# Attention and feed-forward sandwich on one core: preparation of x in five steps, more x buffers, weight tiles one per unit, a place of its own for a pair's first product

## The chip, the cores and the metric

One Trainium2 chip, one core. The metric is the device time of one execution in microseconds (us); the median of several runs counts. "Faster" and "slower" mean a difference of more than 0.2%.

## The reference, cut to what matters

Two batches of 2048 rows of 1024 float32 values pass through two residual blocks:

```python
def attn(x, gamma):                       # on the normalized x
    energy = einsum('bit,bjt->bij', x, x)
    attention = softmax(max(energy) - energy)
    return gamma * einsum('bij,bjt->bit', attention, x) + x
def ffn(x, weight, bias, lora_A, lora_B, starts):
    y = einsum('bsd,od->bso', x, weight) + bias
    ...                                   # an adapter of rank 16, chosen by batch, is added
x = x + layernorm(attn(layernorm(x), gamma))
x = x + layernorm(ffn(layernorm(x), ...))
```

## The kernel before, in words

Each batch has 16 row tiles t of 128 rows. Every float32 operand of a product is split into two float16 parts, a high part and the rest, and a product takes three float16 matmuls (`product`, line 594). A batch passes through three stages: energy, attention, feed-forward (`ffn`).

**Energy.** The energy matrix is symmetric, so only blocks on and under the diagonal are multiplied. A unit u = (j, c) multiplies row tile j with up to four row tiles 4c to 4c+3; there are 40 units, U0 to U39, of 1 to 4 blocks. U0 to U23 take j = 0 to 11 in order, U24 to U39 take j = 12 to 15 for each c. After a unit, VectorE (DVE) copies it out with its row minimum (`keep_unit`, line 772), TensorE (PE) turns the blocks of the unit before (`turn_unit`, line 616) into the one bank 3, ScalarE (ACT) copies those out (`copy_turned`, line 1034) and DVE takes their minimum (line 780). SyncE (SP) stores both to memory. PE turns a unit only when the turned blocks before it have been copied out, and each engine works its list strictly in order.

**Preparation of x.** Before row tile t can be used, it is loaded (SP, line 380), measured (DVE, `row_stats`, line 727), its scale is worked out in five small instructions (GpSimd, called POOL, `small_x`, lines 1178 to 1189), it is normalized (ACT, line 998), its high part taken (ACT, line 1011), its rest taken (DVE, `low_x`, line 742), and both are turned by two DMA transposes (SP, `turn_x`, line 394). For every pair of tiles POOL also forms sums and differences for a fast matrix product (`sums_x`, four instructions, lines 1196 to 1201), which are split by ACT (lines 1016 and 1017), POOL (line 1206) and DVE (line 747). All this is one step T(t) of each engine, in which tile t is finished and tile t+2 begun. Four x buffers (`xbuf`) are reused in turn, so the load of t+2 waits until the sums of tile t-2 are split.

**Order.** A list `order[b]`, written once and walked by all five engines, says after which unit each step stands. For batch 0, T0 to T5 stand before U0, and the others after chosen units; a step A (line 413 and following) loads and splits the adapter, and eight steps W(0) to W(7) prepare the weight tiles. They stand after U5, U7, two after U9, two after U11, two after U14. For W of batch 0, PE turns the tile (line 632), ACT copies it (line 1117), PE multiplies the adapter (line 594), DVE adds (line 811), ACT takes the high part (line 1121), POOL the rest (line 1281), SP stores. In batch 1 turning and copying fall away. The adapter's matrix B (`b_raw`, line 519) is loaded once, at the start, in three transfers of short pieces.

**Attention** goes in eight pairs of row tiles. A pair has seven products k = 0 to 6 (`attend`), each of 24 matmuls of 512 columns, into three banks used in turn. ACT copies product 0 out (`evacuate_first`, line 1064) into the left half of the pair's first row buffer `c_rows(2*pp)[:, 0:512]`; DVE adds product 1 and then product 2 to it (`evacuate`, lines 833 and 835), and the others follow (lines 838 to 847). The row buffer holds the pair before until its residual is formed (DVE, line 869), so the copy waits for that residual. On DVE the residuals of the pair before stand at k = 0 and k = 1, `evacuate` of product 1 at k = 2, the subtraction of the row minimum for the next pair (line 818) behind it. ACT's exponentials (line 1045), row sums (line 1070) and high parts (line 1058) and POOL's sums (lines 1233 to 1246) follow from that subtraction.

**Feed-forward** has 16 row tiles, 48 matmuls each; DVE adds the bias and measures (lines 893, 727), POOL and ACT finish the tile. In batch 0, beside its tiles 4 to 9, the steps T0 to T5 of batch 1 are done.

## Time and profile before

| | us |
|---|---|
| median of 3 runs (1669.32 to 1671.09) | 1670.95 |
| the profiled execution, its own time | 1669.45 |
| its span, first to last instruction | 1667.7 |
| PE busy | 1405.6 (84%) |
| DVE, POOL, ACT busy | 867.8, 684.9, 525.9 |

The profile's busy times are averages over the six stages; where PE stood still is read from its waits and its timeline. The profiled execution lies 1.5 us under the median and 1.75 us over its span.

### The profile page before, as it was taken

The numbers are of one execution on the slowest core, as the hardware profiler recorded it, in microseconds if no ns is written. First come the engines' busy times: TensorE is split into PE (matmuls) and PEld (weight loads), VectorE is DVE, ScalarE is ACT, GpSimd is POOL, SyncE is SP. The second block draws the span as 40 slices with busy tenths as digits, with TensorE's granted clock in tenths as the row PEclk, the third lists the DMA queues.
The fourth block names the chain that finished last, engine by engine and source line by source line (L and its number), as shares of the span: only waits on it lengthen the run. The fifth ranks groups of instructions, "written<-read, shape, count | busy, mean of one in ns | idle before, by whom it ended". The sixth has DMA issues, their size and how long they took to land.

```text
span 1667.7 us, 18165 instructions
## 1 busy us (share of the span) xinstructions
PE 1405.6 (84%) x6880; PEld 680.2 (41%) x6880; DVE 867.8 (52%) x1220; ACT 525.9 (32%) x532; POOL 684.9 (41%) x696
## 2 busy tenths in 40 slices
PE   2376969999898988996696677999989998989997
PEld 1153535544343433442244334455434443434443
DVE  4442333367777765554334423333777777654333
ACT  4242321243333333143223212212333333332332
POOL 6443130345555551355433432313455555513333
PEclk8686989999999999997897779899999999999999
DMA  6565443444444446585645644444444444465663
GB/s 143 138 182 187 160 130 121 155 159 152 151 152 152 152 151 196 132 202 137 140 127 132 161 147 127 124 135 131 159 152 152 152 151 152 151 202 130 159 154 114
DMA packets 287543, 250.31 MB, mean 150 GB/s; under 512 B 145280, under 2 KB 248704, under 8 KB 282848
## 3 DMA queue, kind: packets, MB, share of 16 engines
q1 hardware_dynamic: 287456, 249.15, 50.7%
q8 instruction: 55, 0.90, 0.2%
q14 instruction: 32, 0.26, 0.1%
HBM read 135.86 MB, written 79.69 MB: 129 GB/s over the span
## 4 chain that ended last, share of the span: by engine, by line
PE 22%; DVE 11%; POOL 6%; ACT 5%; DMA 3%; issue 3%; SPq 1%; ACTq 0%; POOLq 0%; DVEq 0%
PE banks L594 21%; DVE bn L727 3%; DMA smem<-in_L_attn_x 2%; ACT smem L1070 2%; POOL xmem L1234 1%; DVE xmem L859 1%; DVE smem L869 1%; DVE coef L854 1%; POOL xmem L1240 1%; POOL xmem L1233 1%; DVE xmem L823 1%; DVE xmem L818 1%; ACT xmem L1045 1%; PE banks L616 1%; ACT xmem L1058 1%
## 5 line engine op out<-in xcount | busy, mean ns | idle before, releaser
L594 PE MATMUL banks<-vmem,xmem 128*128 128x512 f16 x2688 | 610.1, 390 | 53.4 <-ACT xmem L1064 53.4
L594 PE MATMUL banks<-xmem 128*128 128x512 f16 (+4 forms) x2400 | 440.0, 346 | 53.4 <-DVE vmem L811 38.5
L594 PEld LDWEIGHTS banks<-vmem,xmem 128*128 128x128 f16 x2688 | 268.0, 100 | 389.2 <-issue 93.6
L594 PE MATMUL banks<-xmem,vmem 128*128 128x512 f16 x1440 | 322.3, 387 | 37.8 <-DVE vmem L893 33.1
L594 PEld LDWEIGHTS banks<-xmem 128*128 128x128 f16 (+1 forms) x2400 | 226.1, 104 | 246.3 <-issue 43.0
L594 PEld LDWEIGHTS banks<-xmem,vmem 128*128 128x128 f16 x1440 | 142.6, 99 | 217.2 <-issue 49.0
L823 DVE TENSOR_TENSOR xmem<-xmem 128x1024 f16<-128x1024 f32 x112 | 157.0, 1402 | 140.6 <-ACT xmem L1058 140.6
L1058 ACT ACTIVATE xmem<-xmem 128x1024 f16<-128x1024 f32 x112 | 116.4, 1047 | 167.0 <-POOL xmem L1240 112.2
L727 DVE BATCH_NORM_STATS2 bn<-smem 128x6 f32<-128x512 f32 x128 | 82.3, 685 | 127.9 <-DMA smem<-in_L_attn_x 126.5
L1034 ACT ACTIVATE smem<-banks 128x512 f32<-128x512 f32 (+3 forms) x72 | 37.7, 523 | 306.7 <-PE banks L616 306.6
L772 DVE TENSOR_SCALAR_CACHE_REDUCE smem<-banks 128x512 f32<-128x512 f32 (+2 forms) x80 | 48.3, 607 | 159.4 <-PE banks L594 159.0
L616 PE MATMUL banks<-ident,smem 128*128 128x128 f32 x240 | 41.9, 293 | 102.8 <-DVE smem L772 90.5
L1273 POOL TENSOR_TENSOR vmem<-vmem 128x1024 f32<-128x1024 f32 x29 | 68.3, 2356 | 119.5 <-ACT vmem L1097 119.5
L1224 POOL TENSOR_TENSOR xmem<-xmem,mb 128x2048 f32<-128x2048 f32 x16 | 78.2, 4887 | 83.2 <-DMA xmem<-e_mem 69.9
L879 DVE TENSOR_TENSOR vmem<-vmem 128x1024 f16<-128x1024 f32 x30 | 36.5, 1218 | 139.7 <-ACT vmem L1093 139.6
L1084 ACT ACTIVATE vmem<-vmem,x_nb,x_r 128x1024 f32<-128x1024 f32 x30 | 37.2, 1239 | 198.1 <-DMA vmem<-x_mem 198.1
L1045 ACT ACTIVATE xmem<-xmem,ln 128x2048 f32<-128x2048 f32 x32 | 63.9, 1996 | 71.3 <-DVE xmem L818 66.6
L616 PEld LDWEIGHTS banks<-ident,smem 128*128 128x128 f32 x240 | 31.3, 150 | 116.9 <-DVE smem L772 99.8
L1206 POOL TENSOR_TENSOR vmem<-smem,vmem 128x1024 f16<-128x1024 f32 x16 | 35.2, 2202 | 105.7 <-ACT vmem L1016 105.7
L1246 POOL TENSOR_TENSOR xmem<-xmem 128x1024 f32<-128x1024 f32 x16 | 37.6, 2347 | 84.4 <-DVE xmem L823 84.4
L1233 POOL TENSOR_TENSOR xmem<-xmem 128x1024 f32<-128x1024 f32 x16 | 37.6, 2351 | 80.6 <-ACT xmem L1045 49.1
L1252 POOL TENSOR_TENSOR veps<-mv,x_ee 128x1 f32<-128x1 f32 x32 | 18.8, 587 | 118.6 <-DVE mv L730 118.6
(94 smaller groups left out, 1317.1 us busy)
## 6 DMA issues: line engine op xcount, KB each, us to landing
smem<-in_L_attn_x SPq DMA_DIRECT2D x64, 512.0 KB, 4.6
xmem<-e_mem SPq DMA_DIRECT2D x32, 1024.0 KB, 7.9
smem<-e_mem SPq DMA_DIRECT2D x32, 1024.0 KB, 6.0
e_mem<-smem SPq DMA_DIRECT2D x104, 256.0 KB, 2.6
x_mem<-smem SPq DMA_DIRECT2D x32, 512.0 KB, 2.9
out_x<-vmem SPq DMA_DIRECT2D x32, 512.0 KB, 5.0
vmem<-x_mem SPq DMA_DIRECT2D x30, 512.0 KB, 4.1
xmem<-w_mem SPq DMA_DIRECT2D x4, 2048.0 KB, 9.9
```

The source lines that it names most:

```text
L594: mm = nc.tensor.matmul(ps, left[u], right_[v], start=first and n == 0, stop=last and n == 2)
L616: tr = nc.tensor.transpose(bank(3)[:, i * P:(i + 1) * P], estage[ub % 3][:, i * P:(i + 1) * P], ident[:, :])
L727: one = nc.vector.bn_stats(bn[:, kind, c, :], rows[:, c * BANK:(c + 1) * BANK])
L772: nc.vector.tensor_scalar(estage[ub % 3][:, 0:n * P], bank(ub % 3)[:, 0:n * P], 1.0, None, ALU.mult, ALU.min, accum_out=emin[:, j, 3 - c:4 ...
L823: nc.vector.tensor_tensor(both[:, 1, :, :], left_factor(n), both[:, 0, :, :], ALU.subtract).then_inc(l_done, 1)
L1034: nc.scalar.activation(tstage[v % 2][:, 0:n * P], bank(3)[:, 0:n * P], ACT.Copy).then_inc(et_kept, 1)
L1045: nc.scalar.activation(strip(pp, i), strip(pp, i), ACT.Exp, bias=ln14[:, 0:1], scale=-1.0 / (XS * XS)).then_inc(exp_done, 1)
L1058: nc.scalar.activation(both[:, 0, :, :], left_factor(n), ACT.Copy).then_inc(h_done, 1)
L1224: nc.gpsimd.tensor_tensor(rows, rows, mb[:, 1:2, :].to_broadcast([P, NT, P]), ALU.subtract).then_inc(sub_second, 1)
L1233: nc.gpsimd.tensor_tensor(s1(pp), a_block(pp, 1, 0), a_block(pp, 1, 1), ALU.add).then_inc(sum_done, 1)
L1246: nc.gpsimd.tensor_tensor(a_block(pp, 0, 1), a_block(pp, 0, 1), a_block(pp, 0, 0), ALU.subtract).then_inc(sum_done, 1)
L1273: nc.gpsimd.tensor_tensor(f_y(t), f_x1(t), f_y(t), ALU.add).then_inc(out_ready, 1)
```

## The change

The step T is cut into five kinds, each with its own place in the list: L (load), X (measure, scale, normalize, high part), Y (rest, transposes), S (POOL's sums), H (split of the sums). Z0 is the store of the last weight tile. A tile's kinds stand a unit or more apart. Batch 0 gets eight x buffers instead of four until tile 8 is loaded; the second four lie in space that later holds the split tiles 8 to 11. The weight steps stand one per unit. The loads of `b_raw` go from the start into step A, and A from U3 to U4 (batch 0) or U5 (batch 1). Beside the feed-forward of batch 0 the steps are spread over tiles 3 to 15. Product 0 of a pair gets a place of its own, `t1`, and is copied at k = 1 instead of k = 2.

```diff
-    order = [[("T", t) for t in range(6)], []]
+    steps["start"] = "X0 X1 X2 Y0 X3 Y1 X4 Y2".split()
+    steps["u0"] = {0: "X5 Y3", 1: "Y4", 2: "S0 Y5", 3: "H0 S1 X6", 4: "L8 L9 X7 Y6 A0 S2", 5: "Y7 H1", 6: "L10 L11 W0 H2", 7: "W1 X8",
+                   8: "W2 X9 Y8", 9: "W3 Y9 S3", 10: "W4 H3", 11: "W5 X10", 12: "W6 X11 Y10 S4", 13: "W7 Y11 H4 L12 L13", 14: "S5",
+                   15: "H5 L14 L15 Z0", 16: "X12", 17: "X13 Y12", 18: "Y13", 19: "X14 S6", 20: "X15 Y14", 21: "Y15 H6", 22: "S7", 23: "H7"}
+    steps["u1"] = {4: "X6", 5: "X7 Y6 A0", 6: "W0 Y7", 7: "W1 S3 X8", 8: "W2 H3 X9 Y8 L10 L11", 9: "W3 Y9", 10: "W4 S4 X10", 11: "W5 H4 X11 Y10",
+                   12: "W6 Y11 L12 L13", 13: "W7 S5", 14: "H5", 15: "L14 L15 Z0", 16: "X12", 17: "X13 Y12", 18: "Y13 S6", 19: "X14", 20: "X15 Y14",
+                   21: "Y15 H6", 22: "S7", 23: "H7"}
+    steps["f"] = {3: "L0 L1 L2 L3", 4: "X0", 5: "X1 Y0", 6: "X2 Y1", 7: "X3 Y2 S0", 8: "Y3 H0", 9: "S1 L4 L5", 10: "X4 H1", 11: "X5 Y4 L6 L7",
+                  12: "Y5", 13: "S2", 14: "H2", 15: "L8 L9"}
...
+        def x_rows(b, t):
+            if b == 0 and 4 <= t < 8:
+                return as32(vmem[:, t // 2 + 2, t % 2 * 2048:t % 2 * 2048 + 2048])
+            return xbuf[t % 4]
...
+        def t1(pp):
+            return as32(xm(pp // NP, 60, 2))
...
             def load_x(b, t):
                 g = b * NT + t
-                if t >= 4:
-                    sp.wait_ge(th_done, g - 3)
-                    sp.wait_ge(tle_done, g // 2 - 1)
-                    sp.wait_ge(tlo_done, g // 2 - 1)
+                if t >= (4 if b else 8):
+                    old = g - (8 if b == 0 and t < 12 else 4)
+                    sp.wait_ge(th_done, old + 1)
+                    sp.wait_ge(tle_done, old // 2 + 1)
+                    sp.wait_ge(tlo_done, old // 2 + 1)
...
-            for t in range(4):
+            for t in range(8):
                 load_x(0, t)
...
-            for a in range(NA):
-                sp.dma_start(b_raw[:, :, a * R:(a + 1) * R], ...).then_inc(b_dma, DMA)
...
                     if kind == "A":
+                        if b == 0:
+                            for a in range(NA):
+                                sp.dma_start(b_raw[:, :, a * R:(a + 1) * R], ...).then_inc(b_dma, DMA)
                         load_adapter(b)
...
-            def step_t(b, t):                      # DVE; ACT, POOL and SP likewise
...
+            def step(b, kind, n):
+                if kind == "X":
+                    stats_x(b, n)
+                if kind == "Y":
+                    low_x(b, n)
+                if kind == "H":
+                    low_sums_odd(b, n)
...
                 if k == 1:
                     dve.wait_ge(evac_act, pp + 1)
-                    nc.vector.tensor_tensor(first[:, hi], ps, first[:, lo], ALU.add).then_inc(evac_dve, 1)
+                    nc.vector.tensor_tensor(first[:, hi], ps, t1(pp), ALU.add).then_inc(evac_dve, 1)
                 if k == 2:
-                    nc.vector.tensor_tensor(first[:, lo], ps, first[:, lo], ALU.add).then_inc(evac_dve, 1)
+                    nc.vector.tensor_tensor(first[:, lo], ps, t1(pp), ALU.add).then_inc(evac_dve, 1)
...
+                if b == 0 and t in (8, 10):        # ACT, high_x
+                    act.wait_ge(tle_done, t // 2 - 1)
+                    act.wait_ge(tlo_done, t // 2 - 1)
...
             def evacuate_first(pp):
                 act.wait_ge(pv_ps, 7 * pp + 1)
                 if pp:
-                    act.wait_ge(x1_done, 2 * pp)
-                nc.scalar.activation(c_rows(2 * pp)[:, 0:BANK], pv_bank(7 * pp), ACT.Copy).then_inc(evac_act, 1)
+                    act.wait_ge(evac_dve, 7 * pp - 5)
+                nc.scalar.activation(t1(pp), pv_bank(7 * pp), ACT.Copy).then_inc(evac_act, 1)
...
-                        if k == 2:
+                        if k == 1:
                             evacuate_first(pp)
...
-                    if b == 0 and 4 <= i < 10:
-                        step_t(1, i - 4)
+                    for kind, n in beside_feed[i] if b == 0 else ():
+                        step(1, kind, n)
```

## Rows read from the trace of the kernel before

**Rows 1.** Waits of PE over the span: total us, times, longest us
```profile
PE banks L616 <- DVE smem L772: 90.5, 8, 31.7
PE banks L594 <- ACT xmem L1064: 53.4, 14, 5.9
PE banks L594 <- DVE vmem L811: 38.5, 6, 11.4
PE banks L594 <- DVE vmem L893: 33.1, 5, 10.2
```
**Rows 2.** Stages: window, busy us of PE, PEld, DVE, ACT, POOL; PE clock, DMA
```profile
0.00:331.00 331.00, 230.88 (x1344) 132.30 (x1345) 127.10 (x225) 93.75 (x107) 117.77 (x142) 0.85 0.53 152
875.00:1157.00 282.00, 220.82 (x1279) 123.76 (x1277) 103.31 (x178) 68.78 (x83) 85.63 (x84) 0.86 0.48 139
1157.00:1489.00 332.00, 304.94 (x1361) 135.74 (x1359) 232.68 (x278) 121.82 (x119) 163.12 (x120) 0.95 0.48 158
```
**Rows 3.** PE in order of time, energy of batch 0: start, us, [idle before]
```profile
14.93 10.61 PE L594 MATMUL banks<-xmem 128*128 128x128 f16 x72 [14.93 <-DMA xmem<-vmem]
...
57.48 7.13 PE L594 MATMUL banks<-xmem 128*128 128x512 f16 x24
...
65.54 5.34 PE L594 MATMUL banks<-xmem 128*128 128x512 f16 x24
...
244.71 5.34 PE L594 MATMUL banks<-xmem 128*128 128x512 f16 x24
```
**Rows 4.** Instruction groups, energy of batch 0: count, busy us, mean ns, idle before
```profile
L747 DVE TENSOR_TENSOR vmem<-smem,vmem 128x1024 f16<-128x1024 f32 x8 | 18.3, 2288 | 10.9 <-ACT vmem L1017 10.9
L742 DVE TENSOR_TENSOR vmem<-smem,vmem 128x1024 f16<-128x1024 f32 x16 | 19.9, 1242 | 14.9 <-ACT vmem L1011 14.9
L998 ACT ACTIVATE smem<-smem,x_nb,x_r 128x1024 f32<-128x1024 f32 x16 | 19.7, 1231 | 15.4 <-POOL x_nb L1180 15.4
L1206 POOL TENSOR_TENSOR vmem<-smem,vmem 128x1024 f16<-128x1024 f32 x8 | 17.5, 2186 | 50.4 <-ACT vmem L1016 50.4
L1196 POOL TENSOR_TENSOR smem<-smem 128x512 f32<-128x512 f32 x8 | 10.1, 1263 | 27.6 <-DVE vmem L742 27.6
L1281 POOL TENSOR_TENSOR xmem<-vmem,xmem 128x1024 f16<-128x1024 f32 x4 | 8.5, 2128 | 5.6 <-ACT xmem L1121 5.6
```
**Rows 5.** DMA: SP issuing b_raw; issues with KB each and median us to landing
```profile
3.62 5.39 SPq L519 DMA_DIRECT2D b_raw<-in_L_ffn_lora_B x3
...
xmem<-vmem SPq DMA_TRANSPOSE x64, 3.2
...
b_raw<-in_L_ffn_lora_B SPq DMA_DIRECT2D x3, 64.0 KB, 5.7
```
**Rows 6.** Chain that ended last, attention of batch 1: one round
```profile
1255.61 2.21 DVE xmem L818
...
1298.14 2.21 DVE xmem L818
```
**Rows 7.** Attention in order of time, PE and DVE: start, us, [idle before]
```profile
1253.19 29.00 PE L594 MATMUL banks<-vmem,xmem 128*128 128x512 f16 x120 [5.92 <-ACT xmem L1064]
...
1253.83 0.65 DVE L833 TENSOR_TENSOR xmem<-banks,xmem 128x512 f32<-128x512 f32 x1
```
**Rows 8.** PE in order of time, feed-forward of batch 0, then of batch 1
```profile
663.10 10.52 PE L594 MATMUL banks<-xmem 128*128 128x512 f16 x48
...
820.20 54.65 PE L594 MATMUL banks<-xmem,vmem 128*128 128x512 f16 x240 [6.54 <-DVE vmem L893]
...
1489.00 10.52 PE L594 MATMUL banks<-xmem 128*128 128x512 f16 x48
...
1512.91 145.21 PE L594 MATMUL banks<-xmem,vmem 128*128 128x512 f16 x672 [3.02 <-DMA vmem<-vmem]
```
**Rows 9.** PE in order of time, energy of batch 1
```profile
957.96 10.47 PE L594 MATMUL banks<-xmem 48*128 48x128 f16 x48 [11.43 <-DVE vmem L811]
...
1070.08 5.34 PE L594 MATMUL banks<-xmem 128*128 128x512 f16 x24
```

More of the change, by code:

```diff
@@ L74, in turned_until, with named @@
         return sum(1 for w in turned if w <= u)
-    order = [[("T", t) for t in range(6)], []]
-    for b in range(NB):
-        for u, (j, c) in enumerate(units):
-            order[b].append(("U", u))
-            if j < 12 and c == j // 4:
-                if j == 3:
-                    order[b].append(("A", 0))
-                if 2 <= j <= 7:
-                    order[b].append(("T", j + 4))
-                if 4 <= j <= 8:
-                    order[b] += [("W", w) for w in ((0,), (1,), (2, 3), (4, 5), (6, 7))[j - 4]]
-                if 9 <= j <= 10:
-                    order[b] += [("T", 2 * j - 6), ("T", 2 * j - 5)]
-            order[b] += {25: [("T", NT)], 29: [("Q", 0)], 30: [("Q", 1)], 31: [("Q", 2)], 33: [("Q", 3)],
-                         36: [("Q", 4)], 37: [("Q", 5)], 38: [("Q", 6)]}.get(u, [])
+    steps = {name: [] for name in ("start", "f", "u0", "u1")}
+    steps["start"] = "X0 X1 X2 Y0 X3 Y1 X4 Y2".split()
[7 more added lines that the diff above has]
+                  12: "Y5", 13: "S2", 14: "H2", 15: "L8 L9"}
+    prepare = {29: "Q0", 30: "Q1", 31: "Q2", 33: "Q3", 36: "Q4", 37: "Q5", 38: "Q6"}
+    def named(text):
+        return [(one[0], int(one[1:])) for one in text.split()]
+    order = [named(" ".join(steps["start"])), []]
+    for b in range(NB):
+        for u in range(NU):
+            order[b] += [("U", u)] + named(steps[f"u{b}"].get(u, "")) + named(prepare.get(u, ""))
+    beside_feed = [named(steps["f"].get(i, "")) for i in range(NT)]
     with ExitStack() as ctx:
@@ L255, in f_bank @@
             return 4 + 2 * (g % 2) + c
-        x_dma = [sem(f"x_dma{n}") for n in range(4)]
+        x_dma = [sem(f"x_dma{n}") for n in range(8)]
         xt_dma = [sem(f"xt_dma{n}") for n in range(4)]
@@ L517, in _ @@
             sp.dma_start(gamma_b[:, :], gamma.rearrange("(a n) -> a n", a=1).to_broadcast([P, 1])).then_inc(const_dma, DMA)
-            for a in range(NA):
-                sp.dma_start(b_raw[:, :, a * R:(a + 1) * R], lora_b[a].rearrange("(t p) r -> p t r", p=P)).then_inc(b_dma, DMA)
             for b in range(NB):
                 for kind, n in order[b]:
-                    if kind == "T":
-                        if n == 12:
-                            store_split(b, NK - 1)
-                        step_t(b, n)
+                    step(b, kind, n)
                     if kind == "U":
@@ L529, in _ @@
                     if kind == "A":
+                        if b == 0:
+                            for a in range(NA):
+                                sp.dma_start(b_raw[:, :, a * R:(a + 1) * R], lora_b[a].rearrange("(t p) r -> p t r", p=P)).then_inc(b_dma, DMA)
                         load_adapter(b)
@@ L575, in _ @@
                         load_x1(f + i + 3)
-                    if b == 0 and i == 3:
-                        for t in range(4):
-                            load_x(1, t)
-                    if b == 0 and 4 <= i < 10:
-                        step_t(1, i - 4)
+                    for kind, n in beside_feed[i] if b == 0 else ():
+                        step(1, kind, n)
                     if i:
@@ L901, in _ @@
                 for kind, n in order[b]:
-                    if kind == "T":
-                        step_t(b, n)
+                    step(b, kind, n)
                     if kind == "U":
@@ L984, in _ @@
                         low_x2(f + i + 2)
-                    if b == 0 and 4 <= i < 10:
-                        step_t(1, i - 4)
+                    for kind, n in beside_feed[i] if b == 0 else ():
+                        step(1, kind, n)
                 measure_y(f + NT - 1)
@@ L997, in norm_x @@
                 act.wait_ge(x_small, g + 1)
-                nc.scalar.activation(xbuf[t % 4], xbuf[t % 4], ACT.Identity, bias=x_nb[:, t:t + 1], scale=x_r[:, t:t + 1]).then_inc(xs_done, 1)
+                nc.scalar.activation(x_rows(b, t), x_rows(b, t), ACT.Identity, bias=x_nb[:, t:t + 1], scale=x_r[:, t:t + 1]).then_inc(xs_done, 1)
             def high_x(b, t):
@@ L1159, in _ @@
                         norm_y(b * NT + i - 1)
-                    if b == 0 and 4 <= i < 10:
-                        step_t(1, i - 4)
+                    for kind, n in beside_feed[i] if b == 0 else ():
+                        step(1, kind, n)
                 norm_y(b * NT + NT - 1)
@@ L1310, in _ @@
                         finish_y(f + i - 1)
-                    if b == 0 and 4 <= i < 10:
-                        step_t(1, i - 4)
+                    for kind, n in beside_feed[i] if b == 0 else ():
+                        step(1, kind, n)
                 finish_y(f + NT - 1)
```

81 lines of the change are left out of this document (34 added, 47 removed).

## The prediction

> **What bounds the kernel now.** I read the waits of PE first. Four names hold 216 us of its idle time [rows 1]: DVE's `keep_unit` (L772) and DVE's weight addition (L811) in the energy stages, DVE's bias addition (L893) in the feed-forward of batch 0, ACT's copy of a pair's first product (L1064) in attention. None of these instructions is long; each is late because it stands in its engine's list behind something else that waits. The busy times by stage say the same: in the energy stages PE is busy 231 of 331 us and 221 of 282 us, at a mean clock of 0.85 and 0.86, while DVE and POOL work under 130 us each [rows 2]. So the energy stages are bound by order. Attention is different: there DVE alone works 233 of 332 us [rows 2], and the chain of waits runs through DVE, ACT and POOL. One round, from a subtraction on DVE (L818) to the next, takes 1298.14 - 1255.61 = 42.5 us [rows 6], and neither a matmul nor the copy L1064 stands in it. PE has about 36.6 us of matmuls in a pair, so it must idle near 6 us per pair whatever it waits for by name.
>
> **Part 1: own place for a pair's first product.** Removed: the copy's wait for the residual, so PE's wait at product 3, up to 5.9 us [rows 1, 7]. Added: nothing; the copy's 0.6 us moves up one product on an ACT that idles there. Late next is DVE's addition of product 1 (L833), behind the same residual: it ran at 1253.83 to 1254.48 [rows 7], and PE needs that bank for product 4. So PE gains product 3 (5.2 us of work done before the wait instead of after) and then stops for L833, 1254.5 instead of beginning product 3 at 1253.2 [rows 7]. That puts PE 5.2 - 1.3 = 3.9 us ahead once per batch, not once per pair, for the round of 42.5 us stays [rows 6]. At the end of the stage the first loads of the feed-forward wait for PE's product 5, so the lead is passed on. I take 3.7 us per batch, **-7.4 us**; the bounds are 0 and the whole 53.4 us [rows 1].
>
> **Part 2: feed-forward of batch 0.** Before, it lasts from 663.10 to 820.20 + 54.65 = 874.85, 211.8 us; that of batch 1, with no steps beside it, from 1489.00 to 1512.91 + 145.21 = 1658.12, 169.1 us [rows 8]. The steps cost 42.6 us. They cost it because measuring stood behind a load that had been issued a moment before, in front of DVE's bias addition. Now a load is issued one to five tiles ahead, and Y follows its X a tile later, so no step waits for another engine in the same tile. What remains fits: a tile has 10.4 us of PE; ACT gets 2.3 us more for an X (1.2 of them L998 [rows 4]), DVE 1.5 + 1.2, SP 2.6 for two transposes. POOL's sums, four of 1.26 [rows 4], make 5.1 us and delay the finish of a tile by about 1.4 us where X3 stands ahead of S0. Feed-forward tiles are prepared over one tile ahead of PE, which covers that. Bounds: all 42.6 us come back, or a third is kept because there are now 12 tiles with steps. I take 171: **-40.6 us**.
>
> **Part 3: energy of batch 0.** The mark is U24, the first unit of j = 12, which starts at 244.71 [rows 3]; nothing behind it changes. Work to there at full clock: 78 blocks of 1.33 (24 matmuls of four blocks take 5.34 [rows 3]) are 104, 20 turned units at 0.43 are 9, eight weight tiles at 2.4 are 19, `turn_b` 1: 133 us. Start: the first matmul at 14.9 [rows 3] stays, since SP is done with the eight loads and two small ones at about 5.4 and the first transpose can start at 10.1 only; the four added loads share the DMA with it, 0 to 3 us, taken as 0 because the first tile keeps its place in the queue. U0 to U2 no longer wait behind T4 and T5, which is where the 31.7 us went [rows 1]. But x3 is turned late (Y3 behind X4, X5 and the copy of U0: about 20.5; 2.6 to issue and 3.2 to land [rows 5]), so U3 starts near 27, a wait of 4 us, and ends at 32.5.
>
> Then comes a new wait. `b_raw` is now loaded in A, behind Y6's transposes on SP, and PE stands at `turn_b` right after U4. From the end of U3: turned blocks and their copy 0.9, H0 on ACT 1.0 and on POOL 2.2, S1 5.1 [rows 4], X6 on POOL 1.4 and ACT 2.3, ACT's copy of U3's turned blocks behind it 0.6, SP stores them; on DVE their minimum 0.7, X7 1.5, Y6 1.2; second transpose 1.3; `b_raw` 7.5 (the third issue begins 1.7 after the first, and lands 5.7 later [rows 5]). That is 25.7 us, against 5.6 us of work for PE: it waits 20 us, until about 58. The old order had 13.9 us of waiting at this place.
>
> From U6 on I laid the units out one by one. A weight step takes, from PE's turned tile: ACT copy 1.0, DVE addition 1.2, ACT high part 1.1, POOL rest 2.1 [rows 4]; with an X behind it POOL 1.4 and ACT 2.3 more: 9.5 us until ACT is free for the next turned blocks. PE comes back for bank 3 after some 14.6 us. So most units cost PE nothing, and two weight tiles in a row, which made the waits for L811, no longer occur. It tips where S stands in front of an H or X: U10 to U17 give waits of 4.5, 3.4 and several under 1, together 11 us.
>
> The clock: after its long wait PE's 24 matmuls took 7.13, later 5.34 [rows 3], so a resumption costs 1.8 us. I take it for the waits over 3 us only: 6 us here, 5 in batch 1. The Trainium skill, page "TensorE: Matmul & The Clock Gate", section on the HAM oscillation, says that waits between short bursts of matmuls put the array back to half clock each time, which would speak against many small waits; charged to all 18 waits of my layout it would make 32 us instead of 11. The trace shows both levels, but not which of such short waits trigger it.
>
> Sum: 14.9 + 133 + 4 + 20 + 11 + 6 = 189, **-56 us**. Bounds: without the waits behind A 171, with twice all waits 230.
>
> **Part 4: energy of batch 1.** Before, U24 starts at 1070.08 [rows 9], 195.2 us after 874.85. Work: the same without 8 turned weight tiles, 125 us. A stands at U5 behind X7 and Y6: the end of U4 (18.7), X6's way through DVE, POOL and ACT to 25.7, ACT's copy of U4's blocks, then DVE's minimum, X7, Y6 (29.7), second transpose, load of the adapter landing at 34.8, DVE's and ACT's splitting until 38.1. PE is through U6 at 27.2: a wait of 11 us at W0. In U8 to U16, S3 and S4 stand ahead of X8 and X10 on POOL, so ACT waits 8.6 us and copies turned blocks late: 3.0 + 3.3 + 1.7 + 2.5 + 1.4 + 4.0 + 1.5 + 2.5 = 20 us. X12 waits for the last stored weight tile (Z0): 2. With 5 for the clock: 125 + 11 + 20 + 2 + 5 = 163, **-32 us**. In place of two waits of 11.4 [rows 1, 9] there are many of 2 to 4. Bounds: 140 and 195.
>
> **Sum.** 1669.45 - 7.4 - 40.6 - 56 - 32 = 1533.5 for the profiled execution. It lies 1.5 us under the median, so I forecast **1535 us**.
>
> **Rivals.**
> *The steps are free.* The five queues run far enough ahead that, beyond the waits at A, none of the energy waits appears: 11 + 6 + 20 + 2 + 5 = 44 us less, **1491**. For it: DVE, ACT and POOL are each under half busy there [rows 2]. Against it: POOL's list in U7 to U14 (W 2.1, S 5.1, H 2.2, X 1.4) adds up to 44 us, and PE's work there is 47. 0.15.
> *POOL sets the pace of the energy stages.* Over half of what I gain there is lost, 44 of 88: **1578**. The rest of a sum on DVE (L747) takes 2.29 us where POOL's L1206 runs beside it, that of a tile (L742), with the same shapes, 1.24 [rows 4]; the new order puts L742 beside POOL's S as well. If each of 27 Y later than the start grew by 1.05 us, and POOL's part with it, 28 to 56 us would come in, part of it covered. The Trainium skill, page "SBUF — State Buffer", section "Who interferes with whom", says that a DVE instruction with two SBUF inputs and a POOL instruction that reads SBUF exclude one another; the trace agrees, with the 2.29. 0.20.
> *The copy's wait is real time.* All 53.4 us of it go [rows 1] instead of 7.4: **1489**. Against it: the round of 42.5 us without PE [rows 6]. 0.06.
> *Slower.* Each X becomes a wait of its own: DVE's list holds `keep_unit` behind stats, ACT's holds the turned blocks behind normalization, and PE waits on both. Before, the three DVE waits of PE made 90.5 + 38.5 + 33.1 = 162 us in 19 waits, 8.5 each [rows 1]. After the start there are now 27 X (11 + 10 + 6) spread over as many places. At 8.5 each that is 230 us, 68 more than now, less the 7.4: **1730**. It decides from 6.0 us per X (162/27). Against it: loads are ahead, so the longest link of the old waits, the landing of x, is gone. 0.04.
> That the change does less than it says (the late `b_raw` eating the start's gain, DVE's residual still holding PE) is in the sum already; no net change at all, 1671: 0.02.
>
> **The numbers.** My forecast has 0.53, with 1510 to 1560 as its own range; the rest as given. The range of 1490 to 1590 leaves out the slower case, no change, and about half of the two fast ones. A measurement of this kernel tells about 0.2% from no change. Faster 0.94, same 0.02, slower 0.04.
>
> **What would show it.** Right: PE's waits for L1064 gone and replaced by waits for L833 of about the same total; a round on the chain still 42.5 us; the feed-forward of batch 0 within 5 us of batch 1's; PE's longest wait in batch 0 at `turn_b`, until 55 to 65 us; U24 near 189, and 163 us into batch 1. Wrong: a round under 40 us, a wait for L893 of over 5 us in total, no wait at `turn_b`, or POOL busy without a gap from U7 to U14 with PE waiting behind ACT throughout.

## The result and the profile after

| | before | after |
|---|---|---|
| median, us | 1671.02 (4 runs) | 1557.09 (4 runs, 1551.66 to 1557.60) |
| profiled execution: its time, its span | 1669.45, 1667.7 | 1557.60, 1555.8 |
| PE busy | 1405.6 (84%) | 1385.7 (89%) |

Ratio 0.9311, 95% interval 0.9289 to 0.9334: 114 us faster. The forecast was 1535 us, with 1490 to 1590 as its range. The span fell by 111.9 us; 136 had been expected (7.4 + 40.6 + 56 + 32). Of the 111.9 us, 19.9 are not waits but PE's own busy time, for the same 6880 matmuls: TensorE's mean granted clock rose from 0.916 to 0.959 (1 is the upper of its two levels, 2.4 GHz, 0.5 the lower, 1.2 GHz).

The waits of PE over the span, after (total us, times, longest):

```profile
PE banks L630 <- ACT smem L1045: 28.9, 16, 5.7
PE banks L608 <- DVE xmem L856: 25.4, 13, 2.3
PE banks L608 <- DVE xmem L842: 22.2, 12, 2.4
PE banks L638 <- DMA b_raw<-in_L_ffn_lora_B: 18.9, 1, 18.9
PE banks L608 <- DMA vmem<-vmem: 12.0, 2, 6.5
PE banks L608 <- DVE xmem L809: 10.3, 1, 10.3
PE banks L608 <- DVE vmem L902: 8.7, 3, 4.3
PE banks L608 <- DVE xmem L850: 5.0, 6, 0.8
PE banks L608 <- DVE vmem L820: 4.5, 6, 1.4
```

The four names of [rows 1] answer thus: `keep_unit` (now L781) fell from 90.5 us to 3.4, the weight addition (L820) from 38.5 to 4.5, the bias addition (L902) from 33.1 to 8.7. The copy's 53.4 us are gone as a name, and DVE's additions of the products stand in its place: L842, L856, L850 and 2.3 us more of L853 make 54.9. ACT's copies of turned blocks (L1045, before L1034) went the other way, from 12.3 us to 28.9.

PE in order of time, after (start, us, [idle before]): the waits at `turn_b` and at W0 of batch 1, and U24 of each batch, 165.65 us after the energy stage of batch 1 began at 790.02:

```profile
56.34 1.90 PE L638 MATMUL banks<-ident,b_raw 128*48 128x128 f32 x8 [18.88 <-DMA b_raw<-in_L_ffn_lora_B]
...
187.24 5.34 PE L608 MATMUL banks<-xmem 128*128 128x512 f16 x24
...
790.02 8.02 PE L608 MATMUL banks<-xmem 128*128 128x128 f16 x72
...
827.20 7.03 PE L608 MATMUL banks<-xmem 48*128 48x128 f16 x48 [10.31 <-DVE xmem L809]
...
955.67 1.67 PE L608 MATMUL banks<-xmem 128*128 128x512 f16 x7
```

The same view, where each feed-forward begins and where PE waits in it:

```profile
601.15 3.19 PE L608 MATMUL banks<-xmem 128*128 128x512 f16 x14 [0.70 <-DMA xmem<-xmem]
...
628.41 53.63 PE L608 MATMUL banks<-xmem,vmem 128*128 128x512 f16 x240 [5.49 <-DMA vmem<-vmem]
...
718.05 23.75 PE L608 MATMUL banks<-xmem,vmem 128*128 128x512 f16 x96 [4.04 <-DVE vmem L902]
746.05 44.13 PE L608 MATMUL banks<-xmem,vmem 128*128 128x512 f16 x192 [4.25 <-DVE vmem L902]
...
1371.65 1.68 PE L608 MATMUL banks<-xmem 128*128 128x512 f16 x7 [1.41 <-DMA xmem<-xmem]
...
1399.07 147.21 PE L608 MATMUL banks<-xmem,vmem 128*128 128x512 f16 x672 [6.52 <-DMA vmem<-vmem]
```

Set against [rows 3, 8, 9], these marks account for the whole 111.9 us:

| stretch | before | after | difference | forecast |
|---|---|---|---|---|
| start to U24, batch 0 | 244.7 | 187.2 | -57.5 | -56 |
| U24 to feed-forward, batch 0 | 418.4 | 413.9 | -4.5 | -3.7 |
| feed-forward, batch 0 | 211.8 | 188.9 | -22.9 | -40.6 |
| feed-forward's end to U24, batch 1 | 195.2 | 165.7 | -29.6 | -32 |
| U24 to feed-forward, batch 1 | 418.9 | 416.0 | -2.9 | -3.7 |
| feed-forward, batch 1 | 169.1 | 174.6 | +5.5 | 0 |

The two energy stages did what the working said. Of the 24 us that are missing, 17.7 are in the feed-forward of batch 0 and 5.5 in that of batch 1, whose code the change doesn't touch at all.

### The profile page after: what moved, and what is told of

It reads as the page before. It is cut to its first block, busy times and chain, and to the rows that moved or that the text cites. A ratio compares the mean times of both kernels' runs of the same rounds, so it can differ in the third digit from the quotient of the medians.

```text
span 1555.8 us, 18159 instructions
## 1 busy us (share of the span) xinstructions
PE 1385.7 (89%) x6880; PEld 668.6 (43%) x6880; DVE 870.9 (56%) x1220; ACT 524.6 (34%) x532; POOL 703.5 (45%) x696
## 4 chain that ended last, share of the span: by engine, by line
PE 20%; DVE 10%; POOL 9%; ACT 5%; issue 4%; DMA 3%; SPq 1%; ACTq 0%; POOLq 0%; DVEq 0%
PE banks L608 19%; DVE bn L741 3%; ACT smem L1081 2%; POOL xmem L1241 1%; DVE xmem L868 1%; DVE coef L863 1%; DVE smem L878 1%; POOL xmem L1247 1%; POOL xmem L1240 1%; DVE xmem L832 1%; DVE xmem L827 1%; ACT xmem L1056 1%; ACT xmem L1069 1%; ACT smem L1006 1%; POOL a_r L1188 1%
## 5 line engine op out<-in xcount | busy, mean ns | idle before, releaser
L608 PE MATMUL banks<-vmem,xmem 128*128 128x512 f16 x2688 | 597.8, 383 | 54.2 <-DVE xmem L856 24.7
L608 PE MATMUL banks<-xmem 128*128 128x512 f16 (+4 forms) x2400 | 432.8, 342 | 33.0 <-DMA xmem<-vmem 16.1
L608 PEld LDWEIGHTS banks<-vmem,xmem 128*128 128x128 f16 x2688 | 262.8, 99 | 383.3 <-issue 74.3
L608 PEld LDWEIGHTS banks<-xmem 128*128 128x128 f16 (+1 forms) x2400 | 222.0, 103 | 222.3 <-issue 35.0
L888 DVE TENSOR_TENSOR vmem<-vmem 128x1024 f16<-128x1024 f32 x30 | 37.2, 1238 | 154.8 <-ACT vmem L1104 154.7
L1280 POOL TENSOR_TENSOR vmem<-vmem 128x1024 f32<-128x1024 f32 x29 | 69.4, 2393 | 120.3 <-ACT vmem L1108 120.3
L781 DVE TENSOR_SCALAR_CACHE_REDUCE smem<-banks 128x512 f32<-128x512 f32 (+2 forms) x80 | 48.5, 607 | 107.6 <-PE banks L608 107.3
L789 DVE TENSOR_REDUCE emin<-smem 128x4 f32<-128x512 f32 (+3 forms) x72 | 43.0, 597 | 116.9 <-ACT smem L1045 116.8
L1095 ACT ACTIVATE vmem<-vmem,x_nb,x_r 128x1024 f32<-128x1024 f32 x30 | 37.1, 1237 | 176.8 <-DMA vmem<-x_mem 176.8
L1045 ACT ACTIVATE smem<-banks 128x512 f32<-128x512 f32 (+3 forms) x72 | 37.3, 518 | 152.4 <-PE banks L630 152.4
L741 DVE BATCH_NORM_STATS2 bn<-smem 128x6 f32<-128x512 f32 x120 | 76.9, 683 | 6.0 <-DMA smem<-in_L_attn_x 4.7
L1006 ACT ACTIVATE smem<-smem,x_nb,x_r 128x1024 f32<-128x1024 f32 x28 | 34.7, 1239 | 126.4 <-POOL x_nb L1190 126.4
L630 PE MATMUL banks<-ident,smem 128*128 128x128 f32 x240 | 40.9, 288 | 32.3 <-ACT smem L1045 28.9
```

The costliest lines, as they stand in the source:

```text
L608: mm = nc.tensor.matmul(ps, left[u], right_[v], start=first and n == 0, stop=last and n == 2)
L630: tr = nc.tensor.transpose(bank(3)[:, i * P:(i + 1) * P], estage[ub % 3][:, i * P:(i + 1) * P], ident[:, :])
L741: one = nc.vector.bn_stats(bn[:, kind, c, :], rows[:, c * BANK:(c + 1) * BANK])
L781: nc.vector.tensor_scalar(estage[ub % 3][:, 0:n * P], bank(ub % 3)[:, 0:n * P], 1.0, None, ALU.mult, ALU.min, accum_out=emin[:, j, 3 - c:4 ...
L789: nc.vector.tensor_reduce(emin[:, 4 * c:4 * c + n, 19 - j], tstage[v % 2][:, 0:n * P].rearrange("p (i n) -> p i n", n=P), AX.X, ALU.min).t ...
L1006: nc.scalar.activation(x_rows(b, t), x_rows(b, t), ACT.Identity, bias=x_nb[:, t:t + 1], scale=x_r[:, t:t + 1]).then_inc(xs_done, 1)
```

## The experiments

Each kernel was timed beside the kernel before on the same chip, so ratios are compared. One ratio carries about 0.002, some 3 us; a difference between two versions of under 4 or 5 us shows only in the stretch of the trace where it arises.

**Own place: undone, and alone.** e1 puts the copy of product 0 back (place and moment), e2 makes only this edit, on the kernel before.

```diff
 # e1 (changed kernel); e2 is the reverse, on the kernel before
-                    act.wait_ge(evac_dve, 7 * pp - 5)
-                nc.scalar.activation(t1(pp), pv_bank(7 * pp), ACT.Copy).then_inc(evac_act, 1)
+                    act.wait_ge(x1_done, 2 * pp)
+                nc.scalar.activation(c_rows(2 * pp)[:, 0:BANK], pv_bank(7 * pp), ACT.Copy).then_inc(evac_act, 1)
...
-                        if k == 1:
+                        if k == 2:
                             evacuate_first(pp)
```

Left out here: DVE's additions of products 1 and 2 then read the row buffer again, `first[:, lo]` in place of `t1(pp)`.

> The changed kernel with the copy of a pair's first product put back (into the row buffer, at product 2, behind the residual); everything else as changed. Theory A (the round of 42.5 us on DVE, ACT and POOL sets attention, and PE's lead is given back where the feed-forward begins, because DVE and SP reach x2 of tile 2 no sooner): 1557 us, within 4 either way; a round stays 42.5 us; PE waits for the copy again, some 53 us in 14 waits, and the waits of 55 us for the additions on DVE go. The prediction's own sum (the lead is passed on): 1564.5 us. Rival (PE's wait for the copy was real time): 1603 us or more.

> The kernel before with the own place for the first product alone. Theory A (the lead is given back at the start of each feed-forward): 1671 us, within 4; PE's wait for the copy gone, waits for DVE's additions of about the same total in its place. The prediction's own sum: 1663.6 us. Rival (real time): 1618 us.

e1: 1554.24 us, ratio 0.9318 (0.9299 to 0.9336), the same as the whole change. e2: 1670.74, ratio 1.0016 (1.0003 to 1.0028), no gain. In e1's waits of PE the old name is back with its old total, and nothing is lost by it:

```profile
PE banks L608 <- ACT xmem L1075: 52.4, 14, 5.9
```

So 53 us of a wait are worth nothing, as argued from the round of 42.5 us [rows 6], which is 42.57 after: DVE's subtraction (L827) starts at 330.30 and at 372.87. But the lead of 3.7 us per batch, which the table of stretches shows at the end of attention (4.5 and 2.9 us), doesn't reach the end either. The next run looks for the place where it goes.

**SP's order at the start of the feed-forward.** SP's queue there, after, and DVE's last work on x2 of tile 2 (start, us):

```profile
614.31 8.98 SPq L485 DMA_DIRECT2D x_mem<-smem  x2
623.39 3.04 SPq L519 DMA_TRANSPOSE vmem<-vmem  x2
```
```profile
619.63 1.23 DVE L888 TENSOR_TENSOR vmem<-vmem 128x1024 f16<-128x1024 f32 x1
621.66 1.28 DVE L878 SCALAR_TENSOR_TENSOR smem<-xmem,a_r,smem 128x1024 f32<-128x1024 f32 x1 [0.81 <-POOL a_nb L1190]
```

The rest of x2 is ready at 620.86, but its transposes stand behind the last store of x1, which waits for the residual L878 until 622.94. PE waits 5.49 us for them where it waited 1.66 before. e4 turns the two round:

```diff
                 store_x1(f + NT - 1)
+                turn_x2(f + 2)
                 store_x1(f + NT - 2)
                 for i in range(NT):
-                    if i + 2 < NT:
+                    if i and i + 2 < NT:
```

> The changed kernel; on SP the two transposes of x2 of tile 2 stand ahead of the last store of x1 instead of behind it. Theory A in its form for SP (the transposes wait on SP for the residual behind which that store stands, 2.5 us later than their data): PE's wait of 5.5 and 6.5 us at the start of the two feed-forwards falls by 2.5 us each, 1552 us. Rival (the data come from the same chain on DVE; or later tiles lose what is won): 1557 us, within 2.

1544.70 us, ratio 0.9255 (0.9234 to 0.9277), against 0.9311 some 9 us faster, more than expected. PE's waits there fell from 5.49 and 6.52 us to 2.88 and 1.62, now for DVE's bias addition (L903), and in batch 1 the 672 matmuls behind that wait take 145.20 us instead of 147.21. The feed-forward of batch 1 lasts 1364.97 to 1532.68, 167.7 us instead of 174.6, that of batch 0 184.4 instead of 188.9.

**Own place with SP's order mended.** e10 is e4 with e1's edit on top.

> The changed kernel with SP's order mended (the turned x of tile 2 of the feed-forward ahead of the last store of x1, which alone gave a ratio of 0.9255 to the kernel before) and the copy of a pair's first product back at its old place and buffer. Theory A (with SP's order mended the lead of attention reaches the feed-forward, so own place is worth its 3.7 us per batch there): 7 us slower than with the mended order alone, a ratio of 0.929 to 0.931. Rival B (with the copy at its old place PE has no lead to lose, and the mended order gains nothing beyond what the late copy cost; attention's end is set by the round through DVE): a ratio of 0.925 to 0.927, own place worth nothing even then.

1546.77 us, ratio 0.9260 (0.9244 to 0.9276): rival B. PE in order of time, e4, then e10:

```profile
601.82 10.53 PE L609 MATMUL banks<-xmem 128*128 128x512 f16 x48 [0.69 <-DMA xmem<-xmem]
...
786.24 8.02 PE L609 MATMUL banks<-xmem 128*128 128x128 f16 x72
```
```profile
607.09 10.52 PE L609 MATMUL banks<-xmem 128*128 128x512 f16 x48
...
786.33 8.02 PE L609 MATMUL banks<-xmem 128*128 128x128 f16 x72
```

In batch 0 PE begins the feed-forward 5.3 us earlier with own place and ends it at the same moment: the feed-forward swallows the lead. In batch 1 the two profiled executions still differ by 5.6 us at the last matmul, but this one of e10 is its slowest run, and the medians don't bear it out. Own place is worth between nothing and a few us even then; more isn't settled.

**What sets the pace of the feed-forward.** In the trace after, DVE's H (L761) waits 4 to 9 us for ACT there, with the bias additions behind it. e3 moves DVE's part of each H to the end of the next tile.

```diff
                     for kind, n in beside_feed[i] if b == 0 else ():
-                        step(1, kind, n)
+                        if kind != "H":
+                            step(1, kind, n)
+                    for kind, n in beside_feed[i - 1] if b == 0 and i else ():
+                        if kind == "H":
+                            step(1, kind, n)
```

> The changed kernel; beside the feed-forward of batch 0 DVE's part of each H (the rest of the odd tile's sum) stands one tile later, ACT's and POOL's part where it was. Theory B (H is the one step whose parts stand in one tile: DVE waits in front of its bias addition for ACT's part, 4.3 + 8.4 + 9.3 us, and PE waits behind it 8.7 us, with a slower clock after it): 8.7 to 14 us less, 1543 to 1548 us, and PE's waits for the bias addition under 1 us. Rival (the steps cost by the work they add on DVE, POOL and SP): no change, within 3 us, the waits turn up at another instruction.

1554.23 us, ratio 0.9319 (0.9299 to 0.9339): no change, theory B fell. PE still waits 6.4 us for the bias addition, now at one place, and 13.7 instead of 12.0 for transposes. The reading that came of it: the feed-forward has a round of its own. SP loads x1 of a tile, ACT normalizes it and then y of an earlier tile, POOL adds that and so frees the buffer for the next load. In batch 1, with no steps beside it, each link begins when the one before ends: ACT begins x1 (L1095) at 1420.07 and y (L1108) at 1422.31, POOL adds (L1280) from 1423.61 to 1425.97, SP issues the next load (L507) at 1426.05, and ACT begins that x1 at 1430.42, when it has landed. The round shows in the starts of DVE's rest of x2 (L888), one per tile. After, in batch 0, then in batch 1:

```profile
662.86 1.23 DVE L888 TENSOR_TENSOR vmem<-vmem 128x1024 f16<-128x1024 f32 x1 [5.52 <-ACT vmem L1104]
676.48 1.23 DVE L888 TENSOR_TENSOR vmem<-vmem 128x1024 f16<-128x1024 f32 x1 [8.17 <-ACT vmem L1104]
687.00 1.23 DVE L888 TENSOR_TENSOR vmem<-vmem 128x1024 f16<-128x1024 f32 x1 [3.10 <-ACT vmem L1104]
...
708.07 1.66 DVE L888 TENSOR_TENSOR vmem<-vmem 128x1024 f16<-128x1024 f32 x1 [3.11 <-ACT vmem L1104]
721.70 1.23 DVE L888 TENSOR_TENSOR vmem<-vmem 128x1024 f16<-128x1024 f32 x1 [2.18 <-ACT vmem L1104]
```
```profile
1412.38 1.23 DVE L888 TENSOR_TENSOR vmem<-vmem 128x1024 f16<-128x1024 f32 x1 [5.67 <-ACT vmem L1104]
...
1523.41 1.22 DVE L888 TENSOR_TENSOR vmem<-vmem 128x1024 f16<-128x1024 f32 x1 [5.86 <-ACT vmem L1104]
```

With one X and one Y beside it a tile takes 10.52 us (676.48 to 687.00); with nothing beside it 10.1 (111.03 us for the eleven tiles of batch 1 shown). PE's 48 matmuls take about 10.4. So there is nothing to catch up with beside an X and a Y, and 0.3 us a tile elsewhere. The tile that ends at 676.48 took 13.62: four loads of x were issued just ahead of a pair of transposes (L519) that kept SP for 6.53 us instead of 2.62, and the tile's load of x1 stands behind them; in e11 below, with these loads spread, the tile at that place takes 11.34. The one that ends at 721.70 took 13.63: POOL's S0, from 703.55 to 708.65, stands ahead of the small part of y.

**S in two halves.** e9 tests that reading on POOL alone.

```diff
-{..., 6: "X2 Y1", 7: "X3 Y2 S0", 8: "Y3 H0", 9: "S1 L4 L5", ..., 12: "Y5", 13: "S2", 14: "H2", ...}
+{..., 6: "X2 Y1 R0", 7: "X3 Y2 T0", 8: "Y3 H0 R1", 9: "T1 L4 L5", ..., 12: "Y5 R2", 13: "T2", 14: "H2", ...}
 # R: the first two of the four subtractions of S, T: the other two
```

> The changed kernel with POOL's four subtractions of S0, S1 and S2 beside the feed-forward cut in two pairs, the first pair one tile sooner (R0 behind Y1, R1 behind H0, R2 behind Y5), everything else as changed. Theory A (the feed-forward's own round over SP, ACT, DVE and POOL takes as long as PE's 48 matmuls, so whatever POOL puts ahead of its small part of the normalization of y is lost; S puts in 5.1 us and costs its tile about 3 us, half of it would cost under 1): the three tiles with S give back 2 to 3 us each, the feed-forward of batch 0 falls from 189 to 181 to 184 us and the kernel takes 1548 to 1552 us. Rival B (POOL's length is hidden, the tiles are long because DVE and ACT have more in them): within 2 us of 1557.

1551.02 us, ratio 0.9283 (0.9269 to 0.9298), 5 us under the whole change, which is at the edge of what a ratio shows; the trace has it where it was expected, in the feed-forward of batch 0, 184.6 us instead of 188.9. Theory A; the size is at its lower end. The same tile in e9 takes 10.71 (L888 again), but the three behind it, with X4 and H1 among their steps, still take 11.6, 14.4 and 12.3 (the next starts are 729.58, 743.96 and 756.30):

```profile
707.25 1.23 DVE L888 TENSOR_TENSOR vmem<-vmem 128x1024 f16<-128x1024 f32 x1 [3.10 <-ACT vmem L1104]
717.96 1.23 DVE L888 TENSOR_TENSOR vmem<-vmem 128x1024 f16<-128x1024 f32 x1 [2.23 <-ACT vmem L1104]
```

**The wait at `turn_b`.** e5 takes away PE's longest wait: the loads of `b_raw` and of batch 0's adapter go to the start.

```diff
+            for a in range(NA):
+                sp.dma_start(b_raw[:, :, a * R:(a + 1) * R], ...).then_inc(b_dma, DMA)
+            load_adapter(0)
             for b in range(NB):
...
                     if kind == "A":
-                        if b == 0: ...
-                        load_adapter(b)
+                        if b:
+                            load_adapter(b)
```

> The changed kernel with the loads of lora_B and of batch 0's lora_A issued right behind the loads of x at the start, instead of behind Y6. Theory A (the 18.9 us that PE waits at turn_b is the late load of lora_B, and nothing else is due there): PE is through U4 near 37 us and goes on without a wait at turn_b; what is late next is the chain of W0 (load of the weight, addition on DVE behind X7, copy on ACT), some 5 to 8 us, so the energy stage of batch 0 gets 9 to 14 us shorter and the kernel takes 1543 to 1548 us. Rival B (the order of DVE and ACT behind U4 is the bound, and the load is hidden by it): the wait takes another name in U5 to U8 and the kernel stays within 3 us of 1557. If the wait goes and nothing comes in its place: -19 us, 1538.

1556.92 us, ratio 0.9339 (0.9320 to 0.9357): rival B; the 18.9 us are gone and nothing is gained. PE in e5:

```profile
39.97 1.04 PE L639 MATMUL banks<-ident,b_raw 128*48 128x128 f32 x8
...
48.60 1.08 PE L631 MATMUL banks<-ident,smem 128*128 128x128 f32 x4 [6.26 <-ACT smem L1046]
...
64.07 1.94 PE L647 MATMUL banks<-ident,vmem 128*128 128x128 f32 x8 [7.34 <-DVE xmem L810]
```

Four things took its place: the first matmul starts at 19.74 instead of 15.51, behind the added loads; ACT copies turned blocks late (6.26); DVE's share of A is late (7.34), because the masks of the adapters, 19 tiny instructions from 51.48 to 60.70, stand in A; and PE, coming back from that wait, runs at a granted clock of 0.55. The windows from 64 to 75 us, after, then e5 (window, its length, busy us and count of PE, PEld, DVE, ACT, POOL, granted clock, DMA share, GB/s):

```profile
64.00:75.00 11.00, 11.00 (x108) 8.57 (x107) 6.44 (x7) 5.55 (x7) 5.45 (x3) 1.00 0.82 242
```
```profile
64.00:75.00 11.00, 10.93 (x68) 9.02 (x68) 6.53 (x11) 4.57 (x5) 3.89 (x2) 0.55 0.92 194
```

PE is busy throughout in both; the same 48 matmuls behind the turning of W0 take 4.24 us in one and 7.97 in the other.

**A sooner in batch 1 (e6), POOL's sums behind the X of their unit in batch 1 (e7), weight tiles in pairs again (e8).**

```diff
 # e6
-    steps["u1"] = {4: "X6", 5: "X7 Y6 A0", ...
+    steps["u1"] = {4: "A0 X6", 5: "X7 Y6", ...
 # e7
-    7: "W1 S3 X8", ..., 10: "W4 S4 X10"
+    7: "W1 X8 S3", ..., 10: "W4 X10 S4"
 # e8, both batches: W0 behind U5, W1 behind U7, W2 W3 behind U9, W4 W5 behind U11, W6 W7 behind U14
```

> The changed kernel with A of batch 1 one unit sooner, ahead of X6 (after U4 instead of behind X7 and Y6 after U5). Theory A (PE's 10.3 us at W0 of batch 1 are the adapter's load and splitting, late behind X7 and Y6): the wait falls to 0 to 3 us, and the kernel gets 7 to 10 us faster, 1547 to 1550. Rival B (X6, X7 and Y6 are then late by what A takes on DVE and ACT, and PE waits for the turned x of tile 6 instead): within 3 us of 1557.

> The changed kernel with POOL's sums S3 and S4 of batch 1 behind X8 and X10 of the same unit instead of ahead of them, so that ACT gets POOL's small results of X8 and X10 some 5 us sooner. Theory A (the small waits of PE behind ACT's copies of turned units, L1045, in U8 to U14 of batch 1 are ACT waiting for POOL behind S): they fall from about 8 us in all to 2 to 4, and the kernel gets 4 to 6 us faster, 1551 to 1553. Rival B (POOL's list is what is full there, so S ends later and delays H3, H4 and the parts of weight tiles instead): within 2 us of 1557.

> The changed kernel with the weight tiles in pairs again, W0, W1, then W2 and W3, W4 and W5, W6 and W7 in a row, in both batches, everything else as changed. Theory A (of PE's old 38.5 us behind the weight addition on DVE, about 13 per pair, came from the second tile of a pair finding the only buffers of its chain in use): waits for the weight addition come back at W3, W5 and W7 with 3 to 6 us each, six times; the kernel takes 10 to 30 us more than 1557, 1567 to 1587. Rival B (the pairs cost only because x was measured in the same place, and that is now elsewhere): within 4 us of 1557.

e6: 1553.73 us, ratio 0.9312 (0.9298 to 0.9327): as the whole change, rival B in effect. The wait at W0 is gone, and two others have grown:

```profile
815.93 4.24 PE L608 MATMUL banks<-xmem 48*128 48x128 f16 x48 [0.33 <-DVE xmem L809]
825.60 1.12 PE L630 MATMUL banks<-ident,smem 128*128 128x128 f32 x4 [5.43 <-DVE smem L781]
...
857.45 0.66 PE L630 MATMUL banks<-ident,smem 128*128 128x128 f32 x2 [4.88 <-ACT smem L1045]
```

e7: 1547.43 us, ratio 0.9276 (0.9262 to 0.9290), 6 us faster, the size of theory A, but not by the waits that it named: those behind ACT's copies (L1045) go from 12.8 to 11.4 us in that stage, all of PE's waits there from 28.6 to 24.9. A turned unit just ahead of U24 comes 151.3 us after batch 1's energy stage began, instead of 159.6, and PE is busy 131.4 us there instead of 137.3 with the same matmuls, at a granted clock of 0.91 instead of 0.89. So the larger part of the gain is PE's own time at a higher clock. e8: 1569.21 us, ratio 0.9407 (0.9394 to 0.9421), 16 us slower, theory A:

```profile
PE banks L608 <- DVE xmem L809: 15.7, 1, 15.7
PE banks L608 <- DVE vmem L820: 13.4, 5, 8.9
```

Not six waits of 3 to 6, but 9 us more behind the addition, 5 more behind ACT's copy (L1127), and 5.4 more at W0, which stands one unit sooner here than in the changed kernel, so that this part is not the pairs' doing. One weight tile per unit is thus worth 10 to 16 us of the 112.

**All of it together.** e11 takes SP's order (e4), S in halves (e9), A first (e6) and S behind X (e7), spreads the loads L0 to L3 over three tiles, and mends the start as e5 had shown it: loads behind Y4 and Y5, masks ahead of U0, sums behind the X they had delayed.

```diff
-    start: "... X4 Y2"      u0: 1: "Y4", 2: "S0 Y5", 3: "H0 S1 X6", 4: "L8 L9 X7 Y6 A0 S2", 5: "Y7 H1", 6: "L10 L11 W0 H2", 7: "W1 X8"
+    start: "... X4 Y2 M0"   u0: 1: "Y4 B0", 2: "S0 Y5 B1", 3: "X6 S1", 4: "X7 Y6 A0 H0", 5: "Y7 L8 L9 H1", 6: "W0 S2 L10 L11", 7: "W1 H2 X8"
-    f: 3: "L0 L1 L2 L3", 4: "X0", 5: "X1 Y0"
+    f: 3: "L0 L1", 4: "L2 X0", 5: "L3 X1 Y0"
 # M0: the masks (DVE); B0: loads of b_raw and the adapter, B1: of the first two weight tiles (SP)
```

> All together on the changed kernel: SP's order mended; S beside the feed-forward in two pairs and the loads of x spread over three tiles; in batch 1 A ahead of X6 and S3, S4 behind X8, X10; at the start lora_B, lora_A and the first weight tiles loaded behind Y4 and Y5, the masks of the adapters worked out on DVE ahead of U0 instead of in A, and X6, X7, Y6 and A ahead of the sums H0, S2. Theory A (the waits that are left are a matter of order, each in its own place, and add up): -9 for SP's order, -6 for S beside the feed-forward, -8 for batch 1, and at the start the 18.9 us at turn_b go and a wait of at most 3 comes at W0, -15: 1517 to 1524 us. Rival B (POOL's list is full, and what leaves one place comes back in another): 1530 to 1545 us, with waits behind ACT's copies of turned units of over 25 us in all.

1522.77 us, ratio 0.9109 (0.9090 to 0.9128): as forecast in sum, not in its parts. By the marks, against the trace after: -6.5 to a unit just ahead of U24 in batch 0 (expected -15), -8.1 from there to the end of the feed-forward, -11.8 to the like unit of batch 1, -7.9 in the rest. PE reaches W0 of batch 0 at 49.06 instead of 66.76, 17.7 us sooner, and gives 11 back by U24: 4 in waits (those behind ACT of 4.9 and 3.1 us are new) and 7 in PE's busy time, 115.1 us instead of 107.8 for the same work, at a granted clock of 0.90 instead of 0.96.

e12 takes X and H out of each other's tile: in e11 DVE's H1 stands 6.67 us behind ACT, which waits for POOL's part of X4.

```diff
-    f: 9: "T1 L4 L5", 10: "X4 H1", 11: "X5 Y4 L6 L7", 12: "Y5 R2", 13: "T2", 14: "H2", 15: "L8 L9"
+    f: 9: "T1 L4 L5", 10: "H1", 11: "X4 L6 L7", 12: "X5 Y4", 13: "Y5", 14: "R2", 15: "T2"    u1: 0: "H2", 1: "L8 L9"
-    u0: 5: "Y7 L8 L9 H1", 6: "W0 S2 L10 L11", 7: "W1 H2 X8"
+    u0: 5: "Y7 L8 L9 H1 S2", 6: "W0 L10 L11 H2", 7: "W1 X8"
```

> The version with all of it (ratio 0.9109), with X and H no longer in one tile or unit: beside the feed-forward H1 alone in tile 10, X4 in 11, X5 and Y4 in 12, Y5 in 13, S2 in 14 and 15, and H2, L8, L9 in U0 and U1 of batch 1; at the start S2 behind H1 in U5, and H2 in U6, ahead of X8 in U7. Theory A (what is left of the feed-forward's excess is the tile in which DVE's H1 waits 6.7 us for ACT, and ACT for POOL's small part of X4, with the bias additions queued behind H1; and PE's 4.9 us at 77 us are the same pattern, H2 and X8 in one unit): the tile of 14.4 us falls to 10.5 to 12, the feed-forward of batch 0 gets 4 to 7 us shorter, U24 of batch 0 comes 4 to 6 us sooner: 8 to 13 us less, a ratio of 0.903 to 0.906. Rival B (the tile is long because its loads and transposes are late, or H2 and L8, L9 now hold up the start of batch 1): a ratio of 0.909 to 0.913.

1515.30 us (1511.81 to 1518.39), ratio 0.9068 (0.9051 to 0.9085), the fastest version here and faster than both kernels. Between the two outcomes: the feed-forward of batch 0 got 10.7 us shorter, more than theory A said, and part of that came back elsewhere. DVE's H and rest of x2 in e11, then in e12:

```profile
718.64 1.23 DVE L891 TENSOR_TENSOR vmem<-vmem 128x1024 f16<-128x1024 f32 x1 [7.47 <-ACT vmem L1107]
727.98 2.31 DVE L764 TENSOR_TENSOR vmem<-smem,vmem 128x1024 f16<-128x1024 f32 x1 [6.67 <-ACT vmem L1031]
733.03 1.17 DVE L891 TENSOR_TENSOR vmem<-vmem 128x1024 f16<-128x1024 f32 x1
```
```profile
715.56 1.23 DVE L891 TENSOR_TENSOR vmem<-vmem 128x1024 f16<-128x1024 f32 x1 [7.38 <-ACT vmem L1107]
718.59 1.58 DVE L764 TENSOR_TENSOR vmem<-smem,vmem 128x1024 f16<-128x1024 f32 x1 [1.80 <-ACT vmem L1031]
726.32 1.22 DVE L891 TENSOR_TENSOR vmem<-vmem 128x1024 f16<-128x1024 f32 x1 [3.34 <-ACT vmem L1107]
```

The tile of 14.39 takes 10.76, and PE goes through the last 14 tiles without a pause:

```profile
616.45 146.89 PE L611 MATMUL banks<-xmem,vmem 128*128 128x512 f16 x672 [2.29 <-DVE vmem L905]
```

The feed-forward of batch 0 lasts 169.9 us (593.28 to 763.17), what batch 1's took before with no steps beside it. Batch 1's energy stage, which got H2, L8 and L9, is 3.6 us longer than in e11, its feed-forward 2.7 us, and batch 0's U24 comes only 2 us sooner.

The four more x buffers were not tried by themselves: the order at the start, with eight tiles loaded ahead, needs them. Nor does a run put the whole step T back, so the shares of the buffers and of the spreading in the first stretch are not shown apart.

## Why the prediction was right or wrong

**Part 1, own place.** Right: PE's wait doesn't go, it takes DVE's name (54.9 us for 53.4, though only 22.2 at the addition of product 1 that was named, L842 now), the round stays, and attention hands over 4.5 and 2.9 us sooner, for 3.7 each. Wrong: "so the lead is passed on". It is worth nothing (e1, e2). The next transfers of the feed-forward, x2 of tile 2, stand on SP behind a store that waits for DVE's last residual, and that is late by the round, not by PE; with SP's order mended, the pace of the feed-forward swallows the lead in batch 0 (e10). The rival by which all 53.4 us were real fell with the same runs.

**Part 2, feed-forward of batch 0.** Right in direction; the term was mis-sized: the steps cost 14.2 us (188.9 - 174.6, the two feed-forwards after), where about 2 had been taken, and 42.6 were before. Three sentences failed. "No step waits for another engine in the same tile": H does, for ACT, and ACT for POOL's part of an X of the same tile, 6.7 us with the bias additions queued behind; taking X4 out of H1's tile gave the tile back (e12). "Feed-forward tiles are prepared over one tile ahead of PE, which covers that": being ahead covers a delay once at most, because the round that prepares them takes 10.5 us a tile beside an X and a Y, as long as PE, and 10.1 with nothing beside it; most of each delay stays (e3 moves it, e9 and e12 remove it). POOL's sums "delay the finish of a tile by about 1.4 us": their 5.1 us had been sized right, but the tile with S0 takes 3.1 us more (13.63 for 10.52). The sum of 171 was within reach: e12 has 169.9, by order alone, with H2, L8 and L9 moved out of the stage.

**Part 3, energy of batch 0.** Right to 2 us: U24 at 187.2 for 189, `turn_b` waits 18.9 for 20, the smaller waits behind ACT and DVE come to 12.7 for 11, the first matmul at 15.5. Some of that is luck. The wait of 4 us ahead of U3 did not come (0.61), but U0 to U2 take 10.3 us where 8 had been counted, as they did before [rows 3]. Up to the first load of `b_raw` it took about 21 us from U3's end instead of 18.2, and from there to PE's resumption 3.8 instead of 7.5. PE is busy 139.3 us between 15 and 187, 6 more than the 133 counted; 2.3 of them are in U0 to U2, at a granted clock of 1.00, so the 6 us for the clock are not confirmed. Not seen: behind the load at `turn_b` DVE's masks were almost as late, so that wait by itself was worth nothing (e5).

**Part 4, energy of batch 1.** Right to 3 us: U24 165.7 us after the stage's start for 163, the wait at W0 10.3 for 11, the small waits 18.3 for 20. The term for the clock was too small: PE is busy 137.3 us there, 12 more than the 125 counted at full clock, where 5 had been taken, and the granted clock is 0.77 from 850 to 902 us. The wait for Z0 (2 us) did not show, and the waits came to 28.6 us for 33, which hid it. e7 shows that S ahead of X8 and X10 on POOL costs some 6 us, the larger part by that clock.

**The rivals.** POOL setting the pace of the energy stages: DVE's Y (L756) grew to 1.52 and 1.38 us on average in batch 0, 23.7 us for all 16 against 19.9 [rows 4], so 4 us and not 28 to 56; POOL is busy 35 to 63% of the windows between 813 and 915 us, batch 1's weight steps. Steps free: the waits for A and behind S were there. Slower: the three DVE waits of PE that made 162 us [rows 1] make 16.6 now, with 27 X more spread places; that the landing of x was their longest link, as argued, no run shows by itself.

**The signs.** Of the signs of being wrong one came true, a wait for the bias addition (L893, now L902) of over 5 us in total: it is 8.7. Of the signs of being right, the feed-forward of batch 0 within 5 us of batch 1's did not: it is 14.2 us longer. Both belong to part 2. The signs for the energy stages and the round held.

## What to carry to other kernels

Ask of each stage which round prepares its work, and how long that round takes against the engine it feeds: where both take about the same, a delay put into the round is not made up again, however far ahead it runs. Removing a wait gains only as much as the work behind it could start earlier: before removing the longest one, look up when the next thing in each engine's list could run. In a list walked by several engines, one step that makes B wait for A and another that makes A wait for C don't belong in the same slot.
